# End of the experts' stage: skip diagonals on ScalarE, combining at four tiles in three steps, statistics of 12 batches in the last steps, first convolution head ahead of the meeting

## What was changed

ScalarE makes each head's diagonal in the shared expert's steps, with the skip value as its scale. Routed rows are combined four tiles in three steps instead of one a step. The means of 12 batches come in the step before the last, their roots in the last, and their normalized rows are the first work behind the meeting. The product and kernel buffers grow from 4 to 6 (qT moves to where there is room), head 0 is convolved ahead of TensorE's meeting, the first half of head 1 between the turning of batches 11 and 12, and the loops over the heads are written out.

```diff
@@ -45,7 +45,7 @@
 LCH = (NE - EARLY) * EW // (SHG * CH)
 YBUF = 4
 LH = 16
-KVBUF = 4
+KVBUF = 6
 F2 = 512
 XS, WS, AS = 32.0, 256.0, 16.0
 BS = 128.0
@@ -332,7 +332,6 @@
             return nc.alloc_sbuf_tensor_at(name, shape, dt, offset=o)
 
         kT = conv("kT", [P, KC, B, S], F32)
-        qT = conv("qT", [P, KC, B, S], F32)
         kv = [conv(f"kv{i}", [P, KC, B, HD, HD], F32) for i in range(KVBUF)]
         toep = [conv(f"toep{i}", [P, D], F32) for i in range(KVBUF)]
         skip = conv("skip", [P, LH], F32)
@@ -342,6 +341,7 @@
         ffn_at = rest_at
         xq = ffn("xq", [P, B, D], F32)
         oT = ffn("oT", [P, KC, B, S], F32)
+        qT = ffn("qT", [P, KC, B, S], F32)
 
         ffn_at = rest_at + 2 * D * 4
         xm = [nc.alloc_sbuf_tensor_at(f"xm{i}", [P, D], F32, offset=rest_at + i * D * 4) for i in range(2)]
@@ -394,6 +394,7 @@
         y_stored = [sem(f"y_stored{i}") for i in range(2)]
         gathered = [sem(f"gathered{i}") for i in range(YBUF)]
         xst_full, xshi_ready, xslo_ready, ys_ready, combined = (sem(n) for n in ("xst_full", "xshi_ready", "xslo_ready", "ys_ready", "combined"))
+        skip_loaded = sem("skip_loaded")
         kt_loaded, had_loaded, diag_ready, kv_ready, rows3_ready, xt3_full, qt_ready, y_full, y_used, o_ready, o_turned, conv_added = (
             sem(n) for n in ("kt_loaded", "had_loaded", "diag_ready", "kv_ready", "rows3_ready", "xt3_full", "qt_ready", "y_full", "y_used", "o_ready",
                              "o_turned", "conv_added"))
@@ -618,21 +619,20 @@
 
 
             sp.wait_ge(y_done, U_LATE)
+            sp.dma_start(skip[:], t["skip"]).then_inc(skip_loaded, 16)
             sp.dma_start(kT[:].rearrange("p c b s -> p c (b s)"), chunks(t["ctxT"])).then_inc(kt_loaded, 16)
-            sp.dma_start(skip[:], t["skip"]).then_inc(kt_loaded, 16)
             sp.dma_start(had[:].rearrange("p c n -> p (c n)"), t["had"]).then_inc(had_loaded, 16)
 
             def load_kernel(h, k):
-                sp.dma_start(toep[k][:], t["toep"][bass.ds(h, 1)].rearrange("a m l -> m (a l)")).then_inc(toep_loaded[k], 16)
+                sp.dma_start(toep[k][:], t["toep"][h]).then_inc(toep_loaded[k], 16)
 
             for k in range(KVBUF):
                 load_kernel(k, k)
             meet(sp, experts_done)
 
-            with sp.Fori(0, LH // KVBUF - 1) as i:
-                for k in range(KVBUF):
-                    sp.wait_ge(y_full, KC * KVBUF * i + KC * (k + 1))
-                    load_kernel(KVBUF * i + (k + KVBUF), k)
+            for h in range(KVBUF, LH):
+                sp.wait_ge(y_full, KC * (h - KVBUF + 1))
+                load_kernel(h, h % KVBUF)
             meet(sp, conv_done)
 
 
@@ -718,26 +718,23 @@
                     pool.indirect_dma_start(y[b % YBUF], None, y_rows, bass.IndirectOffsetOnAxis(ap=pos[:, b:b + 1], axis=0)).then_inc(gathered[b % YBUF], 16)
 
 
-            pool.wait_ge(kt_loaded, 32)
-            pool.tensor_tensor(diag[:], ident.unsqueeze(1).to_broadcast([P, LH, P]), skip[:].unsqueeze(2).to_broadcast([P, LH, P]), ALU.mult).then_inc(diag_ready, 1)
-            pool.wait_ge(diag_ready, 1)
-
-            def products(h, k, hr):
-                if hr >= KVBUF:
-                    alone(pool, y_full, KC * h - KC * (KVBUF - 1))
-                alone(pool, toep_loaded[k], h * (16 // KVBUF) + (16 - k * (16 // KVBUF)))
+            pool.wait_ge(kt_loaded, 16)
+
+            def products(h):
+                k = h % KVBUF
+                if h >= KVBUF:
+                    pool.wait_ge(y_full, KC * (h - KVBUF + 1))
+                pool.wait_ge(toep_loaded[k], 16 * (h // KVBUF + 1))
+                pool.wait_ge(diag_ready, h + 1)
                 k0 = toep[k][:, 0:P]
-                pool.tensor_tensor(k0, k0, diag[:, bass.ds(h, 1), :].rearrange("p a l -> p (a l)"), ALU.add)
+                pool.tensor_tensor(k0, k0, diag[:, h, :], ALU.add)
                 for c in range(KC):
-                    kc = kT[:, c, :, bass.ds(h * HD, HD)]
+                    kc = kT[:, c, :, h * HD:(h + 1) * HD]
                     kv_ins = pool.tensor_tensor(kv[k][:, c], kc.unsqueeze(3).to_broadcast([P, B, HD, HD]), kc.unsqueeze(2).to_broadcast([P, B, HD, HD]), ALU.mult)
                 kv_ins.then_inc(kv_ready, 1)
 
-            for k in range(KVBUF):
-                products(k, k, k)
-            with pool.Fori(0, LH // KVBUF - 1) as i:
-                for k in range(KVBUF):
-                    products(KVBUF * i + (k + KVBUF), k, KVBUF)
+            for h in range(LH):
+                products(h)
             meet(pool, conv_done)
 
 
@@ -842,6 +839,11 @@
                     if late:
                         alone(a, late_loaded[n % 2], i * (16 * CH // 2) + (16 * (n // 2) + 16))
                         a.activation(whi[:, bass.ds(i * (CH * LCH) + (EARLY * EW + n * LCH), LCH)], wstage2[n % 2][:], ACT.Copy, scale=WS).then_inc(late_hi, 1)
+                    else:
+                        if n == 0:
+                            a.wait_ge(skip_loaded, 16)
+                        h = bass.ds(i * CH + n, 1)
+                        a.activation(diag[:, h, :].rearrange("p a l -> p (a l)"), ident, ACT.Copy, scale=skip[:, h]).then_inc(diag_ready, 1)
                     expert_hi(idx, n % 2, n >= 2)
 
             with a.Fori(0, SHG) as i:
@@ -1160,7 +1162,9 @@
                 ch.link(v.scalar_tensor_tensor(X[:, b, :], y1[u], share1[:, b:b + 1], X[:, b, :], ALU.mult, ALU.add))
                 v.scalar_tensor_tensor(X[:, b, :], y2[u], share2[:, b:b + 1], X[:, b, :], ALU.mult, ALU.add).then_inc(combined, 1)
 
-            LAG_C = 2
+            def combined_by(k):
+
+                return min(B, max(0, 4 * (k - 1) // 3))
 
             def add_tile(b):
                 combine(b)
@@ -1183,12 +1187,15 @@
                     expert_lo(idx, n % 2)
                     if late and i == 0 and n == 0:
                         places()
-                    if not late and i * CH + n >= LAG_C:
-                        add_tile(i * CH + n - LAG_C)
-                if not late and i == GROUPS - SHG - 1:
-                    for b in range(B - LAG_C, B):
-                        add_tile(b)
-                    v.wait_ge(combined, B)
+                    if not late:
+                        k = i * CH + n
+                        for b in range(combined_by(k - 1), combined_by(k)):
+                            add_tile(b)
+                        if k == (GROUPS - SHG) * CH - 2:
+                            row_means(0, LAST)
+                        if k == (GROUPS - SHG) * CH - 1:
+                            rsqrt(0, LAST)
+                            v.wait_ge(combined, B)
                 alone(v, y_done, i * CH + (base + CH))
                 xg = X[:, bass.ds(i * GT + g0 * GT, GT), :]
                 v.scalar_tensor_tensor(xg, ps[:, 4:4 + GT, 0:D], gate_sh[:], xg, ALU.mult, ALU.add).then_inc(shared_added, 1)
@@ -1217,12 +1224,14 @@
             meet(v, experts_done)
 
 
+            for b in range(LAST):
+                normal(xq[:, b, :], b).then_inc(rows3_ready, 1)
             v.wait_ge(shared_added, GROUPS)
             for b in range(LAST, B):
                 row_stats_of(b)
-            row_means(0, B)
-            rsqrt(0, B)
-            for b in range(B):
+            row_means(LAST, B - LAST)
+            rsqrt(LAST, B - LAST)
+            for b in range(LAST, B):
                 normal(xq[:, b, :], b).then_inc(rows3_ready, 1)
 
             v.tensor_scalar(upc[:, 0:1], wscale[:, 0:1], (2.0 ** 16 / F2 ** 0.5 / 127.0) ** 0.5 / F2, None, ALU.mult)
@@ -1607,35 +1616,40 @@
             pe.wait_ge(ys_ready, BLK)
             with pe.Fori(0, GROUPS - SHG) as i:
                 shared_group(i, SHG, U_LATE)
-            meet(pe, experts_done)
-
-
-            def convolve(h, k, hr):
+
+            def convolve(h, c):
+                k, n = h % KVBUF, KC * h + c
                 pe.wait_ge(kv_ready, h + 1)
-                for c in range(KC):
-                    if hr >= 2:
-                        alone(pe, y_used, KC * h + (c - 3))
-                    for half in range(2):
-                        o = ps[:, 4 * (k % 2) + 2 * c + half, :]
-                        for m in range(c + 1):
-                            cols_in = kv[k][:, m, half * (B // 2):(half + 1) * (B // 2)].rearrange("p b j i -> p (b j i)")
-                            mm = pe.matmul(o, toep[k][:, (c - m) * P:(c - m + 1) * P], cols_in, start=(m == 0), stop=(m == c))
-                    mm.then_inc(y_full, 1)
-
-            convolve(0, 0, 0)
-            for b in range(B):
+                if n >= 4:
+                    pe.wait_ge(y_used, n - 3)
+                for half in range(2):
+                    o = ps[:, n % 4 * 2 + half, :]
+                    for m in range(c + 1):
+                        cols_in = kv[k][:, m, half * (B // 2):(half + 1) * (B // 2)].rearrange("p b j i -> p (b j i)")
```

(22 more changed lines are left out.)

## The computation

```python
def moe_forward(hidden_states, router_w, w1, w2, w_gate, w_up, w_down):
    ...
    combined = (unperm.reshape(T, TOPK, h) * scores[..., None]).sum(axis=1)
    shared = jax.nn.silu(x @ w_gate) * (x @ w_up) @ w_down
    return (combined + shared).reshape(b, s, h)

def _L1_xattn_ref(k, v, q, ssm_kernel, D, head_dim):
    ...
    kv = jnp.einsum('bhil,bhjl->bijhl', k_, v_)
    ...                                   # y = causal convolution of kv with ssm_kernel
    out = y + kv * D[None, None, None, :, None]
    out = jnp.einsum('bijhl,bhil->bjhl', out, q_)

x = x + jnp.tanh(g_ffn[0]) * _L0_ffn_ref(_layernorm(x, axis=-1), ...)
x = x + jnp.tanh(g_xattn[1]) * _L1_xattn_ref(ctx_2048, ctx_2048, _layernorm(x, axis=-1), L1_xattn_ssm_kernel, L1_xattn_D, 8)
```

## Baseline

| | before |
|---|---|
| median of 3 | 848.67 us (848.62 to 850.42) |
| profiled execution, its own time | 851.68 us |
| its span in the profile | 849.9 us |
| granted TensorE clock, mean over the span | 0.934 |
| PE (TensorE matmul) busy | 719.1 us, 85% |
| DVE (VectorE) busy | 570.8 us, 67% |
| ACT (ScalarE) busy | 404.4 us, 48% |
| POOL (GpSimd) busy | 313.8 us, 37% |

### Its profile

The page is one execution under the profiler, slowest core; times in us unless marked ns, Lnnn a source line. Parts: engine busy times, 40 slices in busy tenths (PEclk is TensorE's granted clock), DMA queues, the critical chain, the costliest instruction groups (busy, mean ns, idle before and its releaser), DMA issues.

```text
span 849.9 us, 19056 instructions
## 1 busy us (share of the span) xinstructions
PE 719.1 (85%) x5819; PEld 450.4 (53%) x5820; DVE 570.8 (67%) x1192; ACT 404.4 (48%) x768; POOL 313.8 (37%) x297
## 2 busy tenths in 40 slices
PE   3189989989997779979999999999947999757785
PEld 2056667666764536536666666656523444434443
DVE  5388888988884774533333433336687999989995
ACT  3048777877785533425555655542312000025664
POOL 2725555555564037400000000035494587013332
PEclk9599999999998579989999999999998999859999
DMA  9733323323310024301111111153200000000001
GB/s 306 241 105 98 89 83 89 94 73 92 93 41 2 19 66 150 124 14 45 49 62 56 56 60 51 57 191 95 66 20 7 25 25 19 0 1 6 26 25 45
DMA packets 47152, 58.76 MB, mean 69 GB/s; under 512 B 6658, under 2 KB 40194, under 8 KB 46852
## 3 DMA queue, kind: packets, MB, share of 16 engines
q1 hardware_dynamic: 44036, 49.81, 18.9%
q0 software_dynamic: 3072, 8.39, 3.0%
HBM read 36.42 MB, written 16.52 MB: 62 GB/s over the span
## 4 chain that ended last, share of the span: by engine, by line
PE 59%; DVE 19%; issue 10%; ACT 5%; DVEq 2%; SPq 1%; DMA 1%; POOL 1%; ACTq 1%; POOLq 0%
PE ps L1622 9%; PE ps L1494 6%; PE ps L1496 6%; PE ps L1495 6%; PE ps L1551 4%; PE ps L1552 4%; PE ps L1553 4%; DVE smax L1028 2%; PE ps L1563 2%; PE ps L1407 2%; PE ps L1423 2%; ACT probs L806 2%; DVE xn L940 2%; PE ps L1425 1%; PE ps L1438 1%
## 5 line engine op out<-in xcount | busy, mean ns | idle before, releaser
L669 POOL TENSOR_TENSOR plo<-probs,phi 128x512 f16<-128x512 f32 x96 | 113.1, 1188 | 92.7 <-ACT probs L806 91.9
L1147 DVE SCALAR_TENSOR_TENSOR act<-ps,sil 128x512 f32<-128x512 f32 x71 | 49.0, 690 | 139.7 <-ACT sil L830 139.2
L718 POOL DMA_INDIRECT xnorm<-y_rows,pos x32 | 30.4, 949 | 238.8 <-DMA y_rows<-ys 213.5
L830 ACT ACTIVATE sil<-ps 128x512 f32<-128x512 f32 x71 | 42.4, 597 | 114.3 <-PE ps L1553 63.5
L803 ACT ACTIVATE phi<-ps 128x512 f16<-128x512 f32 x128 | 77.1, 602 | 41.2 <-PE ps L1439 39.3
L1028 DVE TENSOR_REDUCE smax<-ps 128x4 f32<-128x512 f32 x128 | 85.6, 680 | 15.2 <-PE ps L1425 14.9
L1622 PE MATMUL ps<-kv,toep 128*128 128x512 f32 x192 | 85.3, 607 | 9.8 <-DVEq L411 9.2
L806 ACT ACTIVATE probs<-ps 128x512 f32<-128x512 f32 x128 | 76.7, 599 | 1.5 <-POOL plo L669 1.4
L1151 DVE TENSOR_TENSOR alo<-act,ahi 128x512 f16<-128x512 f32 x71 | 52.8, 744 | 30.5 <-ACT ahi L836 30.5
L836 ACT ACTIVATE ahi<-act 128x512 f16<-128x512 f32 x71 | 44.7, 630 | 53.3 <-DVE act L1147 52.8
L1423 PE MATMUL ps<-mqk,c 128*128 128x512 f16 x128 | 49.4, 386 | 21.3 <-issue 16.8
(11 more groups left out here) (241 smaller groups left out, 1999.2 us busy)
## 6 DMA issues: line engine op xcount, KB each, us to landing
wstage<-in_experts SPq DMA_DIRECT2D x32, 384.0 KB, 3.2
xs<-x_rows SPq DMA_DIRECT2D x39, 128.0 KB, 2.0
y_rows<-ys SPq DMA_DIRECT2D x39, 128.0 KB, 1.7
x_rows<-zeros SPq DMA_DIRECT2D x3, 1280.0 KB, 13.4
wstage<-in_experts SPq DMA_DIRECT2D x16, 192.0 KB, 2.4
ctxT<-in_ctxT SPq DMA_DIRECT2D x8, 256.0 KB, 2.6
qst<-qhi SPq DMA_DIRECT2D x16, 128.0 KB
kT<-in_ctxT SPq DMA_DIRECT2D x1, 2048.0 KB
```

The source lines that it names most:

```text
L669: pool.tensor_tensor(plo[:, tr % 4, :], probs[:, tr % 2, :], phi[:, tr % 4, :], ALU.subtract).then_inc(plo_ready[0], 1)
```

## Timing with the edit

The edit cost 1.5% of the run time.

| | before | after |
|---|---|---|
| median of 4 | 848.64 us (848.0 to 850.42) | 861.69 us (859.45 to 864.5) |
| ratio after to before | | 1.0146 (1.0122 to 1.0171) |
| profiled execution, its own time | 851.68 us | 863.46 us |
| its span | 849.9 us | 861.6 us |
| granted TensorE clock, mean | 0.934 | 0.931 |

What follows compares the result with a forecast made beforehand. The prediction took VectorE, held by GpSimd's tensor operations, to bound the stretch where the change acts. Only an earlier convolution start counts, 1 us: 848.7 - 1 = 847.7 us, forecast as 847.5 us, range 842.0 to 852.5.

Steps and rivals of the forecast that it cites:

- VectorE behind GpSimd: Where the change acts, VectorE sets the end and is itself set by GpSimd's tensor operations.
- GpSimd's *running* operation: A VectorE operation with two SBUF operands waits only for the GpSimd operation then running; even a one-column operation took 1.78 us.
- 3.63 us removed from GpSimd: Making the diagonals on ScalarE takes their 3.63 us off GpSimd, counted as a gain.
- up to 2 us on each wait: Over the last five steps, nine dependent operations, 0.17 us each with GpSimd idle, wait up to 2 us each.
- The sum up to the added result: Experts held until GpSimd runs out near 641 instead of ending near 627; shared expert's result added near 642.
- The feared waits of the roots: In the last five steps, the roots are among nine dependent operations expected to wait up to 2 us each for GpSimd.
- The meeting: All engines also wait for the first head's matmuls, to about 644.
- Behind the meeting: 12 rows, the last four statistics and roots, and their turning take about 11.5 us; convolution starts at 655.5, 1 us earlier.
- The way named for a slower result: TensorE, held by VectorE, runs the first head at the lower clock before the meeting: 5 us more, 852.5 us; slower 0.29.

## Afterwards

### Why the prediction was wrong

The main cause of the measured outcome: one VectorE operation, the low half of the activations (activation minus its float16 high half) in the shared expert's step 12, took 24.02 us where it takes 0.69 undisturbed. It stood behind all six heads of products that GpSimd ran without a pause, and was not let in at the end of the operation then running. The runs show it from both sides. With four of the six heads moved behind the normalized tiles and the rest of the change untouched, the kernel took 841.5 us, 0.84% less than before instead of 1.46% more. With one wait of GpSimd on its own result after its first product, the low half took 1.64 us and the kernel 852.0 us, 0.33% more than before.

**What bounds the stretch.** Named rightly: VectorE behind GpSimd. But the prediction said that VectorE waits for GpSimd's *running* operation, up to 2 us each time, and this is the step that failed. It was read from the kernel before, where the additions held up beside the products took 2.0 to 2.1 us and the longest low half 4.37 us. All of them got in at or behind an opening that the change removes: GpSimd's wait for its own diagonals, 0.08 us without an operation. With nothing changed but the diagonals moved to ScalarE, the kernel took 853.9 us (0.46% more than before), and a low half 17.24 us. So the term "3.63 us removed from GpSimd" had the wrong sign.

**How long it waits.** The prediction put up to 2 us on each wait. With two heads made at once and the others held back, with four buffers instead of six, and in the changed kernel, the low half stood behind two, four and six heads and took 7.58, 15.80 and 24.02 us: 4.11 us a head. The Trainium skill, page "SBUF — State Buffer", section "Who interferes with whom", has VectorE and GpSimd share one port pair as an exclusive lock, which a VectorE instruction with two SBUF inputs needs. The traces agree: such operations wait, while the statistics, with one input, kept their 0.41 us beside GpSimd's products in the kernel before. The section also says that issue order decides who blocks. If the recorded start is the issue, the measurement decides otherwise here: a low half recorded at 611.99 us saw 16 later operations of GpSimd start and end before it got in.

**The sum up to the added result.** Predicted near 642, measured 648.22. With pauses behind all of GpSimd's operations it was 641.39, so the estimate fitted the case in which VectorE gets in between GpSimd's operations; in the changed kernel it did not get in. The feared waits of the roots did not come: GpSimd had run out at 635.45, and they took 0.17 us each. With the pauses four of the twelve took 1.74 to 1.86 us, tensor_scalars with one SBUF tensor among them.

**The meeting.** Predicted to be over at 644, 2 us behind the added result, with the first head's matmuls in front of it. It was over at 652.6, 4.4 us behind it, and VectorE stood idle for 3.11 us of them. In TensorE's order the head comes behind the last down-projection, which needs the last low half; its matmuls ran from 647.22 for 5.32 us. That is a cost of the part that moves the head ahead. It stays (3.12 us) where four heads are held back and the roots are short, and it is gone with the pauses behind all of GpSimd's operations: there the roots were slow, the head ran from 634.76 beside them, and the tiles began at 642.83, 1.4 us behind the added result.

**Behind the meeting.** Predicted 11.5 us to the convolution's start, measured 14.8 (652.62 to 667.43). GpSimd's seventh head comes just then, so the 12 normalized tiles took 7.69 us instead of the 3.96 us measured with GpSimd idle, though each reads a single SBUF tensor (beside two values per row): 3.7 us that the sum left out. With the pauses this stretch was nearly as long (642.83 to 657.34). So even there the convolution began 1.8 us behind the predicted 655.5, although the result was added in time.

Together: 8.6 us of the error come before the meeting's end (652.6 against 644), 6.2 of them by the added result and 2.4 by the first head, and 3.3 us come behind it, 11.9 in all (667.4 against 655.5). The median lay 14.2 us above the forecast of 847.5; the 2.3 us left are not placed. The medians before and after differ by 13.05 us, the two profiled executions by 11.8.

**The way named for a slower result**, the first head at the lower clock in front of the meeting, 5 us more, was the wrong one. TensorE did lose its clock while VectorE stood still. The windows of the changed kernel give each stretch's length, busy time and count of each engine, then the granted clock, the DMA share and GB/s:

```profile
600.00:612.00 12.00, 12.00 (x75) 7.19 (x74) 8.89 (x20) 5.08 (x10) 8.31 (x10) 1.00 0.30 87
612.00:636.00 24.00, 4.37 (x27) 2.34 (x24) 24.00 (x2) 0.89 (x2) 23.45 (x17) 0.65 0.00 0
640.00:660.00 20.00, 14.91 (x78) 8.35 (x75) 14.89 (x43) 5.45 (x14) 4.85 (x3) 1.00 0.03 7
```

The granted clock fell to 0.65 in the mean, between the levels of 1.2 and 2.4 GHz, in the 24 us in which TensorE was busy for 4.37, but it was back at 1.00 when the first head came, at 647.22. That head's matmuls took 5.32 us. In the kernel before they took 7.79 us, at a granted clock of 0.69 (640 to 648 us), after TensorE had been idle for 9.20 us. The lines of before, then of after:

```profile
640.07 7.79 PE L1622 MATMUL ps<-kv,toep 128*128 128x512 f32 x12 [9.20 <-DVEq L411]
```

```profile
647.22 5.32 PE L1629 MATMUL ps<-kv,toep 128*128 128x512 f32 x12
```

### What to carry to other kernels

Before moving work that a second engine does on a shared port, look at where in its stream it pauses, not only at how long it is busy: a run of tensor operations on GpSimd with nothing to wait for can shut out VectorE for the whole run, and here one wait of 0.1 us in it changed the time by 1%. Waits seen in a trace are a fair price for the next version only if the openings at which they ended are still there. Better still, start such a run where VectorE has little to do on that port: holding back four of the six heads until the normalized tiles were written turned this change from 1.5% slower to 0.8% faster.

### What the runs showed of the hardware

- A VectorE operation with two inputs in SBUF was passed over at up to 16 ends of GpSimd operations in a row (24.02 us), whether it was a tensor_tensor or a scalar_tensor_tensor. In another kernel it was passed over for 17.24 us though it was recorded 0.21 us ahead of the first operation of GpSimd's run.
- A single pause of GpSimd let it in, and with it the alternation: from then on VectorE got in at ends without a pause, none of its operations took over 2.27 us ahead of the meeting, and five of GpSimd's six pairs took 4.10 to 4.37 us instead of 3.73. Why VectorE then goes on getting in was not settled; no run separates how the turn is handed over. Nor was a pause inside the run needed everywhere: the changed kernel's seventh head began at 654.99, after 19.54 us without work for GpSimd and while VectorE was writing normalized tiles, and VectorE got in at the end of each of its operations, no tile taking over 2.12 us.
- The normalization, a tensor_scalar with one SBUF tensor from SBUF to SBUF, is held up by GpSimd as well: 12 of them took 7.69 us beside a head's products and 3.96 us without.
